# Softmax scalars per pair of graphs, tap sums of a convolution on TensorE, two masks on GpSimd, early identity products

## The diff under test

The scalars of the softmax (leaky, leads, logits, weights, row shares, row kinds) are computed once for a pair and not once for a unit. The eight tap sums of conv2 are no longer added by VectorE in place; TensorE multiplies both taps by the identity and accumulates them in a bank, from which ScalarE and VectorE take the high and the low part. The masks of graphs 2 and 3 move from VectorE to GpSimd. TensorE runs 20 identity products ahead of its first degrees, and more of them between the products of the first layer; nothing reads their result. The order of calls changes on all engines; that of the first part is shown.

```diff
@@ -399,6 +401,11 @@
                 pool.wait_ge(own.sem, v)
                 pool.tensor_tensor(bnbias[:, :], bn[:, 1, :], bnt[:, :], ALU.subtract).then_inc(vectors_ready, 1)
 
+            def mask(q):
+
+                pool.wait_ge(adj_loaded[q], 16)
+                pool.tensor_scalar(maskT[:, q // 2, q % 2, :, 0:N], adjT_sb[:, q // 2, q % 2], 0.0, None, ALU.is_gt).then_inc(mask_ready[q], 1)
+
...
                                    ALU.mult).then_inc(kinds_ready, 1)
 
-            pads()
             constants()
             rstd(0, var0, var0_ready, rstd0, rstd0_ready)
             rstd(1, var0, var0_ready, rstd0, rstd0_ready)
             attention_vector()
             row_kinds(0)
-            row_kinds(1)
             rstd(2, var0, var0_ready, rstd0, rstd0_ready)
             shifts(2, mv0, rstd0, rstd0_ready, shift0, shift0_ready)
-            row_kinds(2)
-            row_kinds(3)
+            mask(2)
+            mask(3)
+            vectors()
+            pads()
             rstd(0, var1, var1_ready, rstd1, rstd1_ready)
+            row_kinds(1)
             rstd(1, var1, var1_ready, rstd1, rstd1_ready)
-            vectors()
             rstd(2, var1, var1_ready, rstd1, rstd1_ready)
             shifts(2, mv1, rstd1, rstd1_ready, shift1, shift1_ready)
 
...
+            def tap_sum(a):
+
+                pe.wait_ge(ident_ready, 1)
+                pe.wait_ge(conv2_loaded[a // 4], 16)
+                if a == 0:
+                    pe.wait_ge(wa_ready, 1)
+                result = P_sums[a // 4][:, D * (a % 4):D * (a % 4 + 1)]
+                pe.matmul(result, ident[:, :], w2_raw[:, 2 * a, :], start=True, stop=False)
+                pe.matmul(result, ident[:, :], w2_raw[:, 2 * a + 1, :], start=False, stop=True).then_inc(sums_full, 1)
+
             def degrees(q):
 
                 t, g = q // 2, q % 2
+                pe.wait_ge(ends_ready, 1)
                 pe.wait_ge(mask_ready[q], 1)
+                if q == 3:
+                    pe.wait_ge(w2_low, 2)
                 for hi in range(HALVES):
                     for hj in range(HALVES):
                         last = pe.matmul(P_z[q][:, DEG + 2 * hi:DEG + 2 * hi + 2], maskT[:, t, g, hj, 128 * hi:128 * (hi + 1)],
...
+            warm_up(12)
+            spare(1)
+            spare(1)
+            spare(1)
+            spare(1)
+            spare(1)
+            spare(1)
+            spare(1)
+            spare(1)
             degrees(0)
+            degrees(1)
             attention_weights()
+            spare(1)
+            spare(1)
             neighbours(0)
-            degrees(1)
+            tap_sum(0)
+            tap_sum(1)
+            neighbours(1)
+            tap_sum(2)
+            tap_sum(3)
             project(0)
-            neighbours(1)
+            spare(1)
+            tap_sum(4)
+            spare(1)
+            spare(1)
             project(1)
+            tap_sum(5)
+            spare(1)
+            spare(1)
+            spare(1)
+            tap_sum(6)
+            tap_sum(7)
             degrees(2)
+            spare(1)
+            spare(1)
+            spare(1)
+            spare(1)
+            spare(1)
+            spare(1)
+            spare(1)
+            spare(1)
             degrees(3)
             neighbours(2)
+            hidden_state(0)
             project(2)
-            hidden_state(0)
             hidden_state(1)
+            conv1(0)
+            messages(0)
...
-            def weights(u):
-
-                t, b = blocks(u)
-                act.wait_ge(sdiff_ready, u + 1)
+            def weights(t):
+
+                b = slice(0, BLOCKS)
+                act.wait_ge(sdiff_ready, t + 1)
...
-                if k1 > TAPS:
-                    act.wait_ge(sums_ready, 1 if k1 <= TAPS + 4 else 2)
-                act.wait_ge(conv2_loaded[0 if k1 <= CONV2_CUTS[0][1] else 1], 16)
-                copy(w2H[:, k0:k1, :], w2_raw[:, k0:k1, :]).then_inc(w2_high, 1)
+                if n < 2:
+                    act.wait_ge(sums_full, 4 * (n + 1))
+                    raw = P_sums[n][:, :].rearrange("p (k d) -> p k d", k=4)
+                else:
+                    act.wait_ge(conv2_loaded[0 if k1 <= CONV2_CUTS[0][1] else 1], 16)
+                    raw = w2_raw[:, k0:k1, :]
+                copy(w2H[:, k0:k1, :], raw).then_inc(w2_high, 1)
 
             def hidden_high(u):
                 t, c = columns(u)
...
@@ -976,76 +1032,76 @@
             loads()
             table()
             front(0)
-            w1_weights()
-            row_counts(0)
             front(1)
             attention_weights()
+            row_counts(0)
+            row_counts(1)
             sums_out(0)
-            row_counts(1)
+            sums_out(1)
             weights(0)
+            w1_weights()
+            conv2_high(0)
             far_part(0)
+            normalise(2, x_sb, rstd0, shift0, shift0_ready, n0, n0_ready[2])
+            elu(0)
+            far_part(1)
+            conv2_high(1)
+            conv2_high(2)
+            front(2)
+            row_counts(2)
+            elu(1)
+            ih_weights()
+            conv2_high(3)
+            row_counts(3)
+            conv2_high(4)
+            hh_weights()
+            sums_out(2)
             weights(1)
-            sums_out(1)
-            far_part(1)
-            elu(0)
-            normalise(2, x_sb, rstd0, shift0, shift0_ready, n0, n0_ready[2])
-            elu(1)
-            front(2)
-            conv2_high(0)
-            row_counts(2)
-            hh_weights()
...
+                b = slice(0, BLOCKS)
+                dve.wait_ge(own.sem, done["leaky", t])
+                done["leads", t] = own.mark(dve.tensor_scalar(lead[:, t, b], erow[:, t, b], -1.0, NEG, ALU.mult, ALU.add))
+
+            def logits(t):
+                b = slice(0, BLOCKS)
+                dve.wait_ge(own.sem, done["leads", t])
+                dve.wait_ge(kinds_ready, t + 1)
                 dve.scalar_tensor_tensor(sdiff[:, t, 0, b], lead[:, t, b], 0.0, has[:, t, 1, b], ALU.max, ALU.mult)
                 dve.scalar_tensor_tensor(sdiff[:, t, 1, b], lead[:, t, b], 0.0, has[:, t, 0, b], ALU.min,
                                          ALU.mult).then_inc(sdiff_ready, 1)
 
-            def row_shares(u):
-
-                t, b = blocks(u)
-                dve.wait_ge(pexp_ready, u + 1)
+            def row_shares(t):
+
+                b = slice(0, BLOCKS)
...
@@ -1189,16 +1247,11 @@
             def ih_weights():
                 low(ih_high, ihL[:, :, :], ih_raw[:, :, :], ihH[:, :, :], ih_low)
 
-            def conv2_sums(i):
-                a0, a1 = ((0, 4), (4, SUMS))[i]
-                dve.wait_ge(conv2_loaded[i], 16)
-                even, odd = [w2_raw[:, 2 * a0 + h:2 * a1:2, :] for h in range(2)]
-                dve.tensor_tensor(w2_raw[:, TAPS + a0:TAPS + a1, :], even, odd, ALU.add).then_inc(sums_ready, 1)
-
             def conv2_low(n):
                 k0, k1 = W2_GROUPS[n]
                 dve.wait_ge(w2_high, n + 1)
-                dve.tensor_tensor(w2L[:, k0:k1, :], w2_raw[:, k0:k1, :], w2H[:, k0:k1, :].bitcast(F32),
+                raw = P_sums[n][:, :].rearrange("p (k d) -> p k d", k=4) if n < 2 else w2_raw[:, k0:k1, :]
+                dve.tensor_tensor(w2L[:, k0:k1, :], raw, w2H[:, k0:k1, :].bitcast(F32),
                                   ALU.subtract).then_inc(w2_low, 1)
 
             def hidden_low(u):
...
+            ones()
+            statistics(1, x_sb, st0)
             statistics(0, x_sb, st0)
             moments(0, st0, mv0)
             variance(0, mv0, var0, var0_ready)
-            statistics(1, x_sb, st0)
             moments(1, st0, mv0)
             variance(1, mv0, var0, var0_ready)
+            mask(1)
+            mask(0)
+            constants()
             normalise(0, x_sb, mv0, rstd0, rstd0_ready, n0, n0_ready[0])
-            constants()
             normalise(1, x_sb, mv0, rstd0, rstd0_ready, n0, n0_ready[1])
-            mask(0)
             front_low(0)
-            mask(1)
+            front_low(1)
+            scores(1)
+            scores(0)
+            leaky(0)
+            leads(0)
+            logits(0)
+            statistics(2, x_sb, st0)
+            moments(2, st0, mv0)
+            variance(2, mv0, var0, var0_ready)
+            row_shares(0)
+            conv2_low(0)
+            attended(0)
+            grown(0)
             w1_weights()
-            front_low(1)
-            scores(0)
-            scores(1)
-            leaky(0)
+            scores(2)
+            residual(0)
+            attended(1)
+            statistics1(0)
+            conv2_low(1)
+            moments(0, st1, mv1)
             leaky(1)
-            leads(0)
+            grown(1)
+            variance(0, mv1, var1, var1_ready)
             leads(1)
-            logits(0)
-            conv2_sums(0)
-            row_shares(0)
-            statistics(2, x_sb, st0)
+            residual(1)
+            front_low(2)
```

(279 more changed lines are left out.)

27 lines of the change are left out of this document (9 added, 18 removed).

## The computation

```python
def layer0(x, adj, W, a):                       # graph attention
    h = x @ W
    s = einsum('bnf,f->bn', h, a[:F, 0] + a[F:, 0])
    e = leaky_relu(s, 0.2)[:, :, None]
    att = softmax(where(adj > 0, e, -9e15), axis=2)
    return elu(einsum('bij,bjf->bif', att, h))

def layer1(x, ...):                             # all masks are adj
    xc = transpose(x, (0, 2, 1))
    h = relu(bn1(conv1d(xc, conv1_w, 0)))       # 1 tap
    h = bn2(conv1d(h, conv2_w, 8))              # 17 taps
    x_conv = transpose(relu(h + xc), (0, 2, 1))
    s = x @ w_se.T + b_se
    A = exp(-squared_distances(s)) * adj
    x_nmp = einsum('bnm,bmd->bnd', A, relu(x @ w_msg.T + b_msg))
    return gru(concat([x_conv, x_nmp]), x)      # gates r, z, n of w_ih, w_hh

h = maximum(layernorm(x), 0)                    # x: (32, 256, 128), adj: (32, 256, 256)
x = x + layer0(h, adj, W, a)
h = maximum(layernorm(x), 0)
x = x + layer1(h, adj, ...)
```

## Baseline

| what | value |
|---|---|
| median of 3 runs | 78.21 us |
| the profiled execution's own time, and its span | 78.09 us, 76.6 us |
| busy share of TensorE, its weight loads, VectorE, ScalarE, GpSimd | 75%, 69%, 73%, 55%, 18% |
| chain that ended last: TensorE, VectorE, issue, DMA | 50%, 17%, 11%, 10% |
| subtraction on VectorE for the low part of conv2's weights (w2L, 512 or 640 columns), mean of one of six | 707 ns |
| subtraction for hhL on VectorE | 0.55 us, at 26.86 us |
| last row normalised for unit 1 (n, L1098) | the four of units 0 and 1 run from 25.83 us to 26.95 us |
| first conv1 product of pair 0, last one | at 29.23 us, at 30.80 us |

### Profiler output for the unedited kernel

How to read it: one execution, slowest core, us unless ns; L and a number is a source line. 1 busy time by engine, 2 the same in 40 slices (tenths; PEclk the granted TensorE clock), 3 DMA queues, 4 the chain that set the end, 5 groups by cost and what they waited for, 6 DMA issues and landing times.

```text
span 76.6 us, 1596 instructions; the slowest of 8 cores (75.5 to 76.6 us)
## 1 busy us (share of the span) xinstructions
PE 57.7 (75%) x363; PEld 53.1 (69%) x363; DVE 56.1 (73%) x200; ACT 42.3 (55%) x103; POOL 13.9 (18%) x45
## 2 busy tenths in 40 slices
PE   0000579825397998999999999999999999999300
PEld 0000658724395996899998789998989999888200
DVE  0067577898999868989989368997007479999980
ACT  0001743256973849697489959340729871947320
POOL 4216242017039980000510000000000000000000
PEclk9999999999999999999999999999999999999975
DMA  0889999770000000000000000000000000001024
GB/s 0 170 143 265 291 312 270 181 260 2 0 4 0 0 4 4 0 9 0 0 0 0 0 0 9 0 0 0 0 0 0 13 0 0 0 4 69 0 69 137
DMA packets 2601, 4.24 MB, mean 55 GB/s; under 512 B 288, under 2 KB 1568, under 8 KB 2592
## 3 DMA queue, kind: packets, MB, share of 16 engines
q1 hardware_dynamic: 2160, 3.62, 16.5%
q10 hardware_dynamic: 432, 0.53, 3.0%
HBM read 3.62 MB, written 0.52 MB: 54 GB/s over the span
## 4 chain that ended last, share of the span: by engine, by line
PE 50%; DVE 17%; issue 11%; DMA 10%; ACT 4%; ACTq 2%; DVEq 2%
DMA mid_raw<-mid 10%; PE bank L445 8%; PE bank L446 7%; PE bank L447 7%; PE bank L579 3%; PE bank L580 3%; PE bank L588 3%; PE bank L537 3%; PE bank L493 2%; PE bank L500 2%; DVE st L1079 2%; PE bank L618 2%; DVE sdot L1114 2%; PE bank L491 2%; DVE x L1173 1%
## 5 line engine op out<-in xcount | busy, mean ns | idle before, releaser
L468 PE MATMUL bank<-maskT 128*128 128x2 f32 x16 | 3.7, 342 | 10.5 <-DVE maskT L1070 10.5
L468 PEld LDWEIGHTS bank<-maskT 128*128 128x128 f32 x16 | 3.7, 328 | 10.8 <-issue 10.8
L445 PE MATMUL bank<-diffH,w2H 128*128 128x256 f32 x34 | 10.2, 301 | 0.0
L446 PE MATMUL bank<-diffH,w2L 128*128 128x256 f32 x34 | 9.6, 282 | 0.0
L447 PE MATMUL bank<-diffL,w2H 128*128 128x256 f32 x34 | 9.6, 282 | 0.0
L405 POOL TENSOR_TENSOR rstd<-var,minus_half 128x2 f32<-128x2 f32 (+1 forms) x6 | 5.3, 887 | 15.1 <-DVE var L1092 15.1
L445 PEld LDWEIGHTS bank<-diffH,w2H 128*128 128x128 f32 x34 | 6.4, 189 | 0.4
L446 PEld LDWEIGHTS bank<-diffH,w2L 128*128 128x128 f32 x34 | 6.4, 189 | 0.1
L447 PEld LDWEIGHTS bank<-diffL,w2H 128*128 128x128 f32 x34 | 6.4, 189 | 0.0
L1266 DVE TENSOR_TENSOR aff<-aff,adjT_sb 128x512 f32<-128x512 f32 x4 | 2.7, 690 | 4.5 <-ACT aff L935 4.4
L819 ACT ACT_TABLE_LOAD x1 | 1.3, 1283 | 7.3 <-DVE maskT L1065 7.3
(11 more groups left out here) (163 smaller groups left out, 194.6 us busy)
## 6 DMA issues: line engine op xcount, KB each, us to landing
adjT_sb<-adjT SPq DMA_DIRECT2D x3, 256.0 KB, 10.8
w_raw<-conv SPq DMA_DIRECT2D x1, 576.0 KB, 10.9
w_raw<-conv SPq DMA_DIRECT2D x1, 512.0 KB, 8.7
out<-c SPq DMA_DIRECT2D x4, 128.0 KB, 1.8
ih_raw<-ih SPq DMA_DIRECT2D x1, 384.0 KB, 10.9
adjT_sb<-adjT ACTq DMA_DIRECT2D x1, 256.0 KB, 5.9
x_sb<-tokens SPq DMA_DIRECT2D x1, 256.0 KB, 9.3
hh_raw<-hh SPq DMA_DIRECT2D x1, 192.0 KB, 10.7
```

The source lines that it names most:

```text
L445: pe.matmul(result, wH, mH, start=start, stop=False, skip_group_check=shared)
L446: pe.matmul(result, wL, mH, start=False, stop=False, skip_group_check=shared)
L468: last = pe.matmul(P_z[q][:, DEG + 2 * hi:DEG + 2 * hi + 2], maskT[:, t, g, hj, 128 * hi:128 * (hi + 1)], maskT[:, t, g, hj, N:N + 2], sta ...
```

## Measured

Slower: a run takes 1.2% more time than it did.

The kernel became slower: 79.17 us, the median of 4 runs (78.88 to 79.38), against 78.26 us in 4 runs of the kernel before; the ratio is 1.0119, 95% interval 1.0078 to 1.016.

What follows compares the result with a forecast made beforehand. VectorE bounds the first layer, TensorE the second. About 2.5 us off VectorE, 0.4 us of load wait and 0.5 us of rate, less 0.8 us, start the dense part 2.6 us earlier: 75.6 us, range 74.0 to 77.2 us.

Steps and rivals of the forecast that it cites:

- about 0.8 us given back: Forecast loss in the first layer from GpSimd's masks delaying its power operations, ScalarE's longer list and tap sums waiting for loads.
- at over 0.5 us each: Forecast length of each mask moved to GpSimd, counted within the 0.8 us loss.
- The strongest way to the other side: GpSimd's masks or held TensorE queue delay pair 1's degrees and unit 0's rstd; VectorE stalls over 3 us; 79.0 us; slower: 0.05.
- identity products that would bring the full rate forward: Between the last projection and conv1, early identity products may bring TensorE's faster rate forward, worth some 0.5 us.
- two other terms: ScalarE's longer list and TensorE tap sums waiting for loads, which share the 0.8 us loss with GpSimd's masks.
- VectorE's freed time: Before unit 1's rows are normalised, VectorE loses 3.6 us of work and gains two subtractions, so about 2.5 us remain.
- 2.6 us: How much earlier the dense part, TensorE's second-layer work, should start: near 28.5 us.
- The second layer passes a later or earlier start on to the end: TensorE's full busy share in the dense second layer passes the 2.6 us earlier start on.
- The tail: The kernel's end, bound by chains of VectorE and ScalarE, left unchanged in the forecast.
- The wait for mid_raw: ScalarE no longer waits 0.96 us for this load ahead of the first row counts; perhaps 0.4 us lay on the path.
- The feared waits of tap sums for conv2's loads: Tap sums on TensorE wait for loads: part of the 0.8 us loss, and as a held queue part of the slower case.

## Afterwards

### Why the prediction was wrong

The prediction was 75.6 us, from 74.0 to 77.2 us, with 9 chances in 10 for faster. The kernel took 79.17 us.

**The main cause: GpSimd's list in front of the second layer's rstd.** The change puts two masks on GpSimd and moves the batch-norm vectors and the pads ahead of the rstd of unit 0 (the reciprocal root of the variance, which scales its rows). The masks take 2.97 us there, the rest until the rstd 4.27 us, so that the rstd starts 1.98 us after its variance (23.76 against 21.78 us). Behind it wait the row kinds of pair 1, VectorE's normalisation of unit 0 (1.36 us idle) and, in VectorE's order, the moments and the rows of unit 1. With the vectors and pads put behind the rstd alone the kernel took 77.18 us (ratio to before 0.9828, interval 0.9761 to 0.9895); with the two masks back on VectorE alone it took 76.93 us (0.979, 0.9744 to 0.9836). Either edit turns 1.2% slower into about 2% faster.

The prediction did have this term, within "about 0.8 us given back", with the masks "at over 0.5 us each". That size failed: a mask took 1.50 us on GpSimd and 0.42 us on VectorE, 3.6 times as much, and the vectors and pads that had moved ahead of the rstd weren't in the sum at all. The Trainium skill ("GPSIMD Engine Reference", section 4.1, Engine selection) sends elementwise work on a tile to VectorE and calls one-input operations on GpSimd "roughly line-rate". For this comparison of 512 columns the trace bears out the first and not the second.

The strongest way to the other side was named nearly as it came: masks on GpSimd that delay the rstd of unit 0, and VectorE stalled in order, 79.0 us. It was given 1 chance in 20. That its time is so near is in part luck, as it was to come from a stall of over 3 us, and VectorE stood idle for 1.36 us. The list of calls on GpSimd against the time of the variance would have priced it: the masks could not start before the shifts ended at about 18.8 us in the kernel before, and the vectors alone ran there from 25.55 to 28.69 us.

**TensorE's rate: no gain came where it was priced.** The prediction gave 0.5 us to identity products that would bring the full rate forward to the stretch between the last projection and conv1. There the granted clock fell to 0.55 and 0.59, the lower of the two levels (1.2 of 2.4 GHz), behind the pauses from 20.6 to 25.4 us: the four products of a projection took 1.06 us as in the kernel before, and conv1's second products 0.41 us each, and 0.28 us before. Ten more identity products in those pauses held the clock at 1.00 and brought the kernel to 78.22 us (0.996, 0.9928 to 0.9993), 1.2 us less. The Trainium skill ("TensorE: Matmul & The Clock Gate", Part 1) puts it so: "the default state is throttled, and activity releases the throttle"; the trace agrees on both sides of the pause. What the early identity products did bring forward is the rate in the first layer (a projection took 0.61 us at 15.77 us, and 1.06 us in the kernel before). Without any of them the clock fell all the same, to 0.50, and the kernel took 80.16 us (1.0179, 1.0136 to 1.0222), about 0.5 us more. That this is the size forecast for another stretch is luck.

**What the two causes cost together.** The stretch from the end of unit 0's variance to the read of conv1 tells them apart; TensorE's level in it is told by the four products of a projection (1.06 us at the lower, 0.61 us at the upper level).

| kernel | level | us from the variance to the read |
|---|---|---|
| before | lower, up to conv1 | 8.23 |
| changed | lower | 9.82 |
| changed, ten more identity products | upper | 8.79 |
| changed, masks back on VectorE, a core whose clock fell | lower | 7.93 |
| the same run, a core whose clock did not fall | upper | 7.35 |

With the vectors and pads put behind the rstd the two levels give the same 7.93 and 7.35 us. GpSimd's list costs 1.9 us at the lower level and 1.4 us at the upper, where the prediction had 0.8 us for it and two other terms together. The clock costs 1.0 us with the late rstd and 0.6 us without. They overlap, since the late rstd makes the longest of the pauses (1.51 us), and so don't add up.

**VectorE's freed time was taken as time of the path.** Some 2.5 us less work on VectorE ahead of unit 1 was to bring the second layer forward by as much. The row that this rested on, 3.96 of 4.00 us busy, was of 20 to 24 us; from 12 to 20 us VectorE was busy 3.27 and 3.69 of 4.00 us before, and 2.91 and 3.26 us in the changed kernel. So part of the work removed became waits. From VectorE's first scores to the end of unit 0's variance it took 11.87 us before and 10.89 us in the changed kernel, 1.0 us less; and with the two masks back on VectorE, 0.76 us of work in the middle of that stretch, it still took 10.86 us. What sets the pace there instead is shown in part: without the identity products the stretch took 11.5 us, so TensorE's rate counts in it. ScalarE, whose list now has high parts of conv2's weights that early, is busy 3.92 of 4.00 us from 16 to 20 us (2.58 us before), but no run takes its order apart.

Even with the masks back on VectorE and GpSimd's delay gone, the gain is (1 - 0.979) x 78.4 = 1.6 us and not 2.6 us. Of the missing 1.0 us some 0.6 us is the clock, by the last two rows of the table; no run takes the rest apart.

**What held.** The second layer passes a later or earlier start on to the end: from the read of conv1 to the start of the last results it took 42.30 us before, 42.52 us in the changed kernel and 71.98 - 29.59 = 42.39 us with the masks back on VectorE. The tail was taken as unchanged, and it was: from the end of the last product to the start of the last results it took 2.04 us in both kernels. The wait for mid_raw is gone, as the prediction had it. The feared waits of tap sums for conv2's loads do not show among TensorE's waits; only the degrees of graph 3 wait 0.7 us for VectorE's low part of the tap sums, which share their bank.

### What to carry to other kernels

Work moved to an engine with a low busy share must be laid on that engine's own list, with times, up to the next operation that others wait for: GpSimd was busy 18% of the span before, and still its sum of 2.97 and 4.27 us in front of one rstd of 0.72 us cost about 2 us. Products that hold TensorE's clock have to be sized to the pause by the measured time of one (0.24 us here): 10 of them saved 1.2 us, and with 21 only 0.5 us of it was left, as they held up the work behind them.

### What was not expected of the hardware

- A comparison of 128x512 to a constant, float32, took 1.50 us on GpSimd and 0.42 us on VectorE.
- The granted clock of the records is no sure sign. In the kernel before it reads 1.00 from 24 to 28 us, and yet the projections took 421 ns each there, as in the changed kernel at 0.55, and the transposes 421 and 428 ns. The Trainium skill ("TensorE: Matmul & The Clock Gate", Seeing it yourself) warns of trusting the recorded clock events alone; durations of the same operation, side by side, told the level here.
